# Grouped-query layer of a four-layer kernel: one product for both key orders, feed-forward rows in the second bank of the keys' pair

### What is the reference?

```python
def _rope(x, cos, sin):
    x0 = x[..., ::2]
    x1 = x[..., 1::2]
    r0 = x0 * cos - x1 * sin
    r1 = x0 * sin + x1 * cos
    return jnp.stack([r0, r1], axis=-1).reshape(x.shape)
...
q = x @ Wq                       # 256 columns
k = x @ Wk                       # 64 columns
v = x @ Wv
...
q = _rope(q, jnp.cos(ang)[None], jnp.sin(ang)[None])
k = _rope(k, jnp.cos(angk)[None, :, None, :], jnp.sin(angk)[None, :, None, :])
...
scores = jnp.einsum('bhqd,bhkd->bhqk', q, k) / jnp.sqrt(jnp.float32(D))
p = jax.nn.softmax(scores, axis=-1)
...
ctx = jnp.concatenate([x, jnp.broadcast_to(slot_mean, x.shape)], axis=-1)
h = jax.nn.gelu(ctx @ w1.T + b1, approximate=False)      # 128 rows
route_logits = (h @ w2.T + b2) / (jnp.abs(tau) + 0.1)
```

### Which lines change?

The two orders of the keys lie side by side in a weight of 128 columns and come out of one product, on partitions 0 to 63 and 64 to 127 of the first bank of a pair. The hidden rows take the second bank of the same pair, so the pair ring has one use fewer in a front. VectorE multiplies the two partition halves in two instructions of 64x512, the second one from partitions 64 to 127 into partitions 0 to 63. The pair of the keys and hidden rows is released by VectorE, after its own read and after ScalarE's (a new signal, `hidden_ready`). In VectorE's order the multiplication of the keys now comes ahead of the additions of the queries. In ScalarE's order the Gelu comes ahead of the high parts of the queries, and in rounds with a back these follow the first exponential of group 1. `spare_t` keeps the memory layout.

```diff
--- before.py
+++ after.py
@@ -36,7 +36,7 @@
 LAYER = [0, 0, 0, 1, 1, 1, 2, 2, 2, 4, 4, 4, 3, 3, 3]
 FRONT = [True, True, False, True, True, False, True, True, False, True, True, True, True, True, False]
 BACK = [False, True, True, False, True, True, False, True, True, False, True, False, False, True, True]
-STEPS_DVE = [(4, 10), (14, 19), {MAIN2: 48, LAST2: 62}, {PRE3: 6, MAIN3: 25, POST3: 6}, {COMB: 13}]
+STEPS_DVE = [(4, 10), (15, 19), {MAIN2: 48, LAST2: 62}, {PRE3: 6, MAIN3: 25, POST3: 6}, {COMB: 13}]
 
 
 def spread(counts):
@@ -199,7 +199,7 @@
 
 def st_plan1(front, back):
     return parts_of(front, back, ("back", [("V", "dve")] + e_uses(0, 0, 2)), ("front", [("T", "act")]),
-                    ("back", e_uses(0, 2)), ("front", [("QQ", "dve"), ("KK", "dve"), ("H", "act")]), ("back", e_uses(1) + e_uses(2) + e_uses(3) + [("OT", "act"), ("OUT", "dve")]))
+                    ("back", e_uses(0, 2)), ("front", [("QQ", "dve"), ("KH", "dve")]), ("back", e_uses(1) + e_uses(2) + e_uses(3) + [("OT", "act"), ("OUT", "dve")]))
 
 
 def pu_plan1(front, back):
@@ -1288,10 +1288,11 @@
         wos = sb("wos", [P, KT, DIM], F32, l1)
         wo1 = sb("wo1", [P, KT, DIM], F32, l1)
         bvs = sb("bvs", [P, 64], F32, l1)
-        turn_k = sb("turn_k", [64, 2, SEQ], F32, l1)
+        turn_k = sb("turn_k", [P, SEQ], F32, l1)
+        spare_t = sb("spare_t", [P, SEQ], F32, l1)
         w1x = sb("w1x", [P, KT, P], F32, l1)
         w1s = sb("w1s", [P, KT, P], F32, l1)
-        wk1 = sb("wk1", [P, KT, 2, 64], F32, l1)
+        wk1 = sb("wk1", [P, KT, P], F32, l1)
         wv1 = sb("wv1", [P, KT, 64], F32, l1)
         slots = sb("slots", [64, DIM], F32, l1)
         w21 = sb("w21", [P, 64], F32, l1)
@@ -1346,6 +1347,7 @@
         gates_out = sig("gates_out", [0, (0, 2), 0, 0], "scalar")
         h_done = sig("h_done", [0, 1, 0, 0], "vector")
         rotated = sig("rotated", [0, (3, 0), 0, 0], "vector")
+        hidden_ready = sig("hidden_ready", [0, (1, 0), 0, 0], "scalar")
 
         def sp_setup1(sp):
 
@@ -1482,15 +1484,15 @@
                 if back:
                     two_scores(3, first, last)
 
-            def project(name, half, weight, width=P, halves=2):
+            def project(name, half, weight):
 
                 if half == 0:
                     for s in st.vacated(l, it, name):
                         pe.wait_ge(*s)
                 for k_ in range(KT):
-                    ins = nc.tensor.matmul(st.tile(l, name)[0:width, half * SEQ:(half + 1) * SEQ], weight[:, k_, :], xnT[:, k_, :],
+                    ins = nc.tensor.matmul(st.tile(l, name)[:, half * SEQ:(half + 1) * SEQ], weight[:, k_, :], xnT[:, k_, :],
                                            start=(k_ == 0), stop=(k_ == KT - 1))
-                if half == halves - 1:
+                if half:
                     ins.then_inc(st.full.sem, 1)
 
             if back:
@@ -1539,7 +1541,7 @@
                     if front and g == 1 and kt == 1:
                         for s in sc.vacated(l, it, "L"):
                             pe.wait_ge(*s)
-                        pe.wait_ge(*done(st, l, it, "H"))
+                        pe.wait_ge(*hidden_ready.at(l, it, 1))
                         for t in range(TT):
                             ins = nc.tensor.matmul(sc.tile(l, "L")[:, t * 64:(t + 1) * 64], hid1[:, t * P:(t + 1) * P], w21[:],
                                                    start=True, stop=True)
@@ -1552,9 +1554,8 @@
                     last_maxima(0, 2)
                     project("QQ", 1, wq1[:, :, P:2 * P])
                     last_maxima(2, 4)
-                    project("KK", 0, wk1[:, :, 0, :], 64)
-                    project("KK", 1, wk1[:, :, 1, :], 64)
-                    project("H", 0, w1x, P, 1)
+                    project("KH", 0, wk1)
+                    project("KH", 1, w1x)
                     last_maxima(4, 6)
                 if back and g == 1:
                     for s in sc.vacated(l, it, "GX"):
@@ -1617,6 +1618,10 @@
                 act.wait_ge(*parts_stored[i].at(l, it))
                 nc.scalar.activation(dst.bitcast(F32R), src, ACT.Copy).then_inc(high_ready.sem, 1)
 
+            def high_queries():
+                for i in range(2):
+                    high(i, parts[:, i, 0, :], rot1[:, i, :])
+
             for g in range(GROUPS):
                 for kt in range(TT):
                     if back:
@@ -1630,6 +1635,8 @@
                             if g == 2 and kt == 0 and hp == 0:
                                 act.wait_ge(*gates_in.at(l, it, 1))
                                 nc.scalar.activation(rz[:], rz[:], ACT.Tanh, scale=0.5).then_inc(gates_out.sem, 1)
+                            if front and g == 1 and kt == 0 and hp == 0:
+                                high_queries()
                         if kt == 0 and g < GROUPS - 1:
                             act_max_rows(act, l, it, g + 1)
                         if kt == 0 and g:
@@ -1641,11 +1648,11 @@
                     if front and g == 3 and kt == 1:
                         act_max_rows(act, l, it, 0)
                 if front and g == 0:
-                    high(0, parts[:, 0, 0, :], rot1[:, 0, :])
-                    high(1, parts[:, 1, 0, :], rot1[:, 1, :])
-                    act.wait_ge(*st.filled(l, it, "H"))
-                    nc.scalar.activation(hid1[:], st.tile(l, "H")[:, 0:SEQ], ACT.Gelu, bias=b11[:, 0:1])\
-                      .then_inc(st.free["act"].sem, 1)
+                    act.wait_ge(*st.filled(l, it, "KH"))
+                    nc.scalar.activation(hid1[:], st.tile(l, "KH")[:, SEQ:2 * SEQ], ACT.Gelu, bias=b11[:, 0:1])\
+                      .then_inc(hidden_ready.sem, 1)
+                    if not back:
+                        high_queries()
                 if front and g == 1:
                     act.wait_ge(*logits_done.at(l, it, 2))
                     for t in range(TT):
@@ -1676,21 +1683,25 @@
                 for j, (m, table) in enumerate(((0, cos1), (1, sin1), (0, sin1), (1, cos1))):
                     step.mark(nc.vector.tensor_tensor(mul1[:, j, :], pair[:, m * SEQ:(m + 1) * SEQ], table[:], ALU.mult))
 
+            def free_queries():
+                step.wait()
+                dve.sem_inc(st.free["dve"].sem, 1)
+
             def add_queries():
-                step.wait()
-                dve.sem_inc(st.free["dve"].sem, 1)
                 nc.vector.tensor_tensor(rot1[:, 0, :], mul1[:, 0, :], mul1[:, 1, :], ALU.subtract).then_inc(rotated.sem, 1)
                 nc.vector.tensor_tensor(rot1[:, 1, :], mul1[:, 2, :], mul1[:, 3, :], ALU.add).then_inc(rotated.sem, 1)
 
             def turn_keys():
 
-                dve.wait_ge(*st.filled(l, it, "KK"))
-                step.mark(nc.vector.tensor_tensor(mul_k[:], st.tile(l, "KK")[0:64, :].rearrange("p (a n) -> p a n", a=2), turn_k[:],
-                                                  ALU.mult))
+                dve.wait_ge(*st.filled(l, it, "KH"))
+                for side in range(2):
+                    at = slice(64 * side, 64 * side + 64)
+                    step.mark(nc.vector.tensor_tensor(mul_k[:, side, :], st.tile(l, "KH")[at, 0:SEQ], turn_k[at, :], ALU.mult))
+                step.wait()
+                dve.wait_ge(*hidden_ready.at(l, it, 1))
+                dve.sem_inc(st.free["dve"].sem, 1)
 
             def add_keys():
-                step.wait()
-                dve.sem_inc(st.free["dve"].sem, 1)
                 nc.vector.tensor_tensor(rot_k[:], mul_k[:, 0, :], mul_k[:, 1, :], ALU.add).then_inc(rotated.sem, 1)
 
             def low(i, dst, src, high):
@@ -1794,8 +1805,9 @@
             if back:
                 maxima(3, 2, 4)
             if front:
+                free_queries()
+                turn_keys()
                 add_queries()
-                turn_keys()
             if back:
                 maxima(3, 4, 6)
             if front:
@@ -3430,11 +3442,11 @@
     w1_1 = arr("L1_ffn_w1")
     a |= {
         "wq1": by_rows(even_odd(arr("L1_attn_Wq"), NH)),
-        "wk1": by_rows(both_orders(even_odd(arr("L1_attn_Wk"), 4))).reshape(P, KT, 2, 64),
+        "wk1": by_rows(both_orders(even_odd(arr("L1_attn_Wk"), 4))),
         "wv1": by_rows(arr("L1_attn_Wv")),
         "wo1": by_rows(arr("L1_attn_Wo")),
         "cos1": np.cos(angle_q) / np.float32(HD), "sin1": np.sin(angle_q) / np.float32(HD),
-        "turn_k": np.stack([np.tile(np.cos(angle_k), (2, 1)), np.concatenate([-np.sin(angle_k), np.sin(angle_k)])], axis=1),
+        "turn_k": np.concatenate([np.tile(np.cos(angle_k), (2, 1)), -np.sin(angle_k), np.sin(angle_k)]),
         "w1x": by_rows(w1_1[:, :DIM].T), "w1s": by_rows(w1_1[:, DIM:].T),
         "b11": columns(arr("L1_ffn_b1")),
         "w21": np.ascontiguousarray(arr("L1_ffn_w2").T),
```

(3 more changed lines are left out.)

### What does the profiler show before the change?

One profiled execution on the slowest core, in us unless ns is written; L12 is line 12 of the kernel. 1 busy time (PEld: TensorE's weight loads), 2 busy tenths in 40 slices (PEclk: granted clock), 3 DMA queues, 4 the chain that ended last, 5 costly groups with the idle time before them and its releaser, 6 DMA issues.

```text
span 3067.7 us, 53706 instructions
## 1 busy us (share of the span) xinstructions
PE 2763.8 (90%) x15686; PEld 1799.2 (59%) x15687; DVE 1868.6 (61%) x4511; ACT 1386.3 (45%) x2011; POOL 401.1 (13%) x374
## 2 busy tenths in 40 slices
PE   5999999999988888888879999999999679999998
PEld 3466556546644444434437777776666456777766
DVE  5666666566647777777746777773112456666653
ACT  1543554464342555555554554442323244444444
POOL 2011101000100000000021121220111222222220
PEclk7999999999997999999998999999999779999999
DMA  7434543643412222212214111122221233334430
GB/s 217 148 125 131 172 142 101 183 147 132 124 35 90 71 70 70 70 57 70 65 56 154 47 48 55 44 89 70 92 79 58 76 104 106 104 110 105 108 97 18
DMA packets 157950, 294.55 MB, mean 96 GB/s; under 512 B 24928, under 2 KB 82656, under 8 KB 149056
## 3 DMA queue, kind: packets, MB, share of 16 engines
q1 hardware_dynamic: 145264, 259.59, 27.8%
q0 software_dynamic: 10464, 28.59, 3.0%
q10 hardware_dynamic: 2160, 5.61, 0.5%
HBM read 194.02 MB, written 99.68 MB: 96 GB/s over the span
## 4 chain that ended last, share of the span: by engine, by line
PE 68%; DVE 12%; DMA 7%; issue 5%; ACT 4%; SPq 2%; POOL 2%; DVEq 0%; ACTq 0%; POOLq 0%
PE bank_u L574 6%; PE pair L558 4%; PE pair L617 4%; PE bank L1993 4%; PE pair L735 4%; PE pair L2144 3%; DVE nmax L912 3%; PE pair L779 3%; PE bank_m L3048 3%; PE pair L3084 3%; PE bank L535 3%; PE bank L2599 3%; PE bank L3048 3%; PE pair L1491 2%; DMA k_a<-parts_dram 2%
## 5 line engine op out<-in xcount | busy, mean ns | idle before, releaser
L818 ACT ACTIVATE probs<-pair 128x1024 f32<-128x1024 f32 x512 | 502.0, 1021 | 224.6 <-PE pair L558 224.0
L912 DVE TENSOR_REDUCE nmax<-bank 128x1 f32<-128x512 f32 x664 | 442.2, 686 | 181.9 <-PE bank L535 134.1
L912 DVE TENSOR_REDUCE nmax<-bank_m 128x1 f32<-128x512 f32 x360 | 246.9, 686 | 119.5 <-PE bank_m L535 73.5
L574 PE MATMUL bank_u<-probs,vext 128*32 128x512 f32 x2048 | 284.7, 629 | 0.6 <-ACT uraw L805 0.5
L558 PE MATMUL pair<-q_a,k_a 98*128 98x512 f32 x512 | 175.7, 445 | 21.1 <-ACT probs L818 12.4
L535 PE MATMUL bank<-k_a,q_a 96*128 96x512 f32 x336 | 151.9, 488 | 44.6 <-DMA k_a<-parts_dram 41.6
L2292 DVE CUSTOM_DVE_ANT_0 bank<-bank,mask_q 128x128 f32<-128x128 f32 (+1 forms) x320 | 119.0, 422 | 94.3 <-PE bank_m L2033 75.5
L799 ACT ACTIVATE mrow<-bank 8x512 f32<-8x512 f32 x87 | 50.1, 576 | 235.3 <-PE bank L544 235.3
L558 PEld LDWEIGHTS pair<-q_a,k_a 98*128 98x128 f32 x512 | 87.9, 198 | 115.8 <-ACT probs L818 76.0
L1464 PE MATMUL bank<-k,q 62*128 62x512 f32 x302 | 113.2, 478 | 26.6 <-DVE nmax L912 26.6
L2144 PE MATMUL pair<-fc,hid 128*128 128x256 f32 x512 | 131.4, 395 | 6.3 <-ACT probs L2185 6.3
(11 more groups left out here) (472 smaller groups left out, 6036.1 us busy)
## 6 DMA issues: line engine op xcount, KB each, us to landing
parts_dram<-parts SPq DMA_DIRECT2D x64, 512.0 KB, 3.4
q<-parts_dram SPq DMA_DIRECT2D x126, 128.0 KB, 2.8
q_a<-parts_dram SPq DMA_DIRECT2D x31, 512.0 KB, 5.3
k_a<-parts_dram SPq DMA_DIRECT2D x31, 512.0 KB, 7.7
xs<-xres SPq DMA_DIRECT2D x24, 512.0 KB, 3.1
xl<-xs SPq DMA_DIRECT2D x24, 512.0 KB, 3.9
x_in<-xg SPq DMA_DIRECT2D x74, 128.0 KB, 2.0
yg_dram<-y_out POOLq DMA_DIRECT2D x72, 128.0 KB, 2.0
```

The lines of the kernel that those rows point to most:

```text
L574: ins = nc.tensor.matmul(bank_u[32 * h:32 * h + 32, :], vext[:, kt, kv(g, h), :], probs[:, kt % 2, h * SEQ:(h + 1) * SEQ], start=(kt == 0) ...
L818: nc.scalar.activation(probs[:, kt % 2, hp * 2 * SEQ:hp * 2 * SEQ + n], st.tile(l, name)[:, 0:n], ACT.Exp).then_inc(st.free["act"].sem, 1)
L912: nc.vector.tensor_reduce(nmax[:, g % 2, qt, h:h + 1], sc.tile(l, name)[:], AX, ALU.max, negate=True).then_inc(sc.free["dve"].sem, 1)
```

### How fast was the old version?

| | us |
|---|---|
| median of 3 runs | 3064.68 |
| lowest, highest | 3061.97, 3066.1 |
| the profiled execution, span | 3067.7 |
| TensorE (PE) busy in the span | 2763.8 (90%) |
| VectorE (DVE) busy | 1868.6 (61%) |
| ScalarE (ACT) busy | 1386.3 (45%) |
| matmuls of line 1491 (projections of L1), first and last start | 919.5, 1486.3 |

### What was expected?

VectorE, nearly unbroken from the query products to the maximum TensorE waits for, was taken to set the time. Seven rounds at 0 to +0.4 us (+1.5) and PRE1 (about 1) gave about +2 us: 3066 us, range 3056 to 3074.

### Did it help?

The edit hardly moved the run time (+0.35%).

The change makes the kernel slower by 0.35%: 3076.0 us against 3066.1 us (medians of 11 runs each), ratio 1.0035 with a 95% interval of 1.0024 to 1.0045. The prediction was 3066 us, in a range up to 3074.

A forecast was written before the change was run, and what follows sets the result against it.

The forecast's parts named there:

- ScalarE kept up: ScalarE in a round: table load does not wait for the product, Gelu ends near 1077.2, one exponential follows, then the copies.
- 0 to 0.4 us more a round: Replay of a round on VectorE's chain: between 0 and +0.4 us, seven times, so +1.5 us.
- the first two waits: VectorE in a round: 0.4 us lost until the last product ends, and some 0.2 us before the keys' release.
- earlier copy of the keys: ScalarE in a round: it is earlier with the keys' copy, which gives back up to 0.35 us.
- the terms of the prediction, 1.5 and 1: +1.5 us over seven rounds, and about 1 us in PRE1, where later additions delay the stacked keys; together about +2 us.
- start of the low parts: Low parts of the queries, after VectorE's two maxima in a round: begin near 1080.4 instead of 1080.01.
- The way to the other side: Behind 1085 TensorE sets the round's rest, about 1.3 of 1.8 us return each, 3055 us; faster by over 0.2%: chance 0.22.

The follow-up runs named there:

- the one that keeps the old products: The kernel before with its three products and plan of pairs, but VectorE releasing queries and multiplying keys before the additions: 3097.54 us against 3067.08, ratio 1.0083.

### Why was the prediction wrong: VectorE's order was priced once, and its idle on TensorE is paid twice?

**What held.** The prediction said that VectorE, not TensorE, sets the time between the query products and the score product that follows, and that the 1.8 us of key products saved per round would therefore not be gained. The trace bears this out: the saved work turned into idle, and TensorE waits 3.08 us for a VectorE maximum. ScalarE kept up, as forecast: its table load runs ahead of the product, and the low parts of the queries begin right behind the maxima.

**The main cause.** The change is slower (3076.0 against 3066.1 us) because VectorE now multiplies the keys, and waits for that and for their product, before it adds the queries. With these two calls swapped back and all else of the change kept, the kernel took 3063.9 us, 3.2 us less than the kernel before on the same chip: the order carries 13.1 us (from 9.9 over to 3.2 under). It costs in two ways.

**First: directly.** The prediction followed one round instruction by instruction and got 0 to 0.4 us more a round. With the full clock (in the changed kernel with TensorE's idle filled) a round takes 82.06 us against 81.40 before, so 0.66 us. VectorE waits 0.38 us for the product and 0.23 us ahead of the release, and the keys in two instructions take 1.41 us instead of 1.21. That sum had the first two waits but put the keys at 1.2 and the two additions at 1.2, where they took 1.3 to the start of the maxima. It also counted on up to 0.35 us back from an earlier copy of the keys; that copy came later, like everything behind the additions. The pass ahead of the seven rounds, which has a front alone (PRE1), lost 1.5 us, forecast 1; with the additions first it lost 0.5. Seven rounds and this pass make 6.1 us, where the terms of the prediction, 1.5 and 1, make 2.5. Two small slips stand in its arithmetic: it wrote 2 for this 2.5, and its terms lead to a start of the low parts near 1080.2, not 1080.4. With 6.1 us in place of its sum it would have come to about 3070.8 us, inside its range.

**Second, and this is the step that failed: the granted clock.** The prediction had no term for it. It treated TensorE's idle as free because TensorE was not the limit. In all seven rounds of the trace the clock is 1.00 until the last microsecond of the idle of 3.08 us and 0.50 (1.2 GHz instead of 2.4) behind it; the eight value products that follow take 1.56 to 1.94 us instead of 1.07. Where the low clock lasts 3.4 us a round of the changed kernel loses next to nothing, 82.06 to 82.20 us against 82.06: VectorE still sets the pace. Where it lasts 13.7 us, the round takes 85.94 us, and in the last 4 us of the stretch TensorE has no idle left (busy for 4.00 us). In this execution the low clock lasted 3.4 us in three rounds, 10 us in the first, 14 us in two, and 10 us twice in the slowest (87.83 us). With twelve useless products in the idle the kernel was 6.3 us faster although it did more (3.6 us over the kernel before on its chip, where the change was 9.9 over). The Trainium skill has such a case in "TensorE: Matmul & The Clock Gate", section "A second HAM failure mode: psum-queue depth-cycling": short idles of TensorE between groups of matmuls make the clock swing, and throughput falls though each idle is small. This case agrees: with the long idle filled, low stretches of 7 us began in three rounds behind waits of only 1.33 and 0.56 us.

**What looked like a gain and was none.** In the plan of the pairs a round with front and back has one use fewer, 38 instead of 39. In the pass behind the seven rounds, which has a back alone (POST1), the values' product therefore no longer falls on the pair whose output VectorE still reads. Before, it waited 1.43 us there; now it starts at once, and with the full clock the last round before it takes 79.94 us instead of 81.66. But the same pass then waits longer for a DMA, 8.35 to 9.14 us in the four kernels with the new plan instead of 6.92, and from its transposition of alpha to the next layer's first transposition it takes 72.0 to 72.7 us instead of 70.6. Little or nothing is left of the 1.7 us.

**The sum does not close.** The waits make 6.1 us, and filling the idle gave 6.3 us back, which is more together than the 9.9 us measured. The kernel with the idle filled was only 3.6 us over the kernel before (at most 5.8 by the interval), although it has all of these waits and still some low clock. So 6.3 us is what the filling shows for the clock, and some 2.5 us or more are gained at a place that was not found.

**The way to the other side** that was named (TensorE limits behind the chain, 3055 us) did not come. With VectorE's old order and the idle filled the kernel took 3061.6 us, 5.1 under the kernel before. The waits in the traces would make it slower (seven rounds at 81.66 instead of 81.40, PRE1 0.5 longer). In the profiled executions layer L1, from its first query product to the next layer's first transposition, took 696.3 us against 695.9 before, so the 5.1 us do not stand in this layer. Behind it, where the code is the same, the profiled execution of the kernel before took 1452.3 us and those of the five others 1447.4 to 1450.7, also the one that keeps the old products (1449.2). These are single executions, and where the 5.1 us come from is open.

Open too is why a low stretch lasts 3.4 us in one round and 14 in the next, with the same work around it, and why its price depends on its place: 3.4 us of low clock cost under 0.2 us behind the idle of 3.08 us, but 1.5 us in the fifth round of the kernel before, where they begin some 4 us later in the round. That the shorter key product alone, with neither order changed, costs or gives anything was not measured.

### What carries over to other kernels?

Work taken from TensorE where it already waits for VectorE only lengthens the wait, and behind a longer wait the clock can fall: look at the granted clock there before calling the saving free. When two VectorE jobs stand between a product and the read that frees TensorE's bank, run first the one whose input is ready; a release placed earlier did not pay here, as the multiplication before it had to wait for its product. And a change of the number of uses in a ring shifts which tile later uses fall on, in other passes too; a wait that goes by it is a gain only if no later wait takes its time.

### What did the runs show of the hardware?

- The granted clock fell behind single TensorE idles of 3.08 us (all seven rounds of the changed kernel) and 2.56 us (six rounds with the additions first; in the first round behind it and a further wait of 1.46 us). It also fell behind pairs of shorter waits, but not each time: behind 1.33 and 0.56 us in three rounds of seven (idle filled), behind 1.45 and 0.55 us in two of seven (additions first, idle filled), and behind 1.07 and 0.55 us in two of seven (kernel before).
- How long it stayed low differed between rounds of the same work: 3.4, about 7, about 10 or about 14 us. In the changed kernel a short stretch cost under 0.2 us a round and one of 14 us about 4; in the kernel before a short one cost 1.5 us.
- A VectorE multiplication that reads partitions 64 to 127 and writes 0 to 63 takes what one on the same partitions takes: 0.69 us for 64x512 (0.681 to 0.694 over the sixteen of both kinds).
- ScalarE's table load for the Gelu began at 1071.03 and was over 6.47 us before the activation, which waited for its product until 1078.78. The wait of the activation does not hold the load back.
